# Entry to a self attention: norm, bias product, projection and rotation in another order and on other engines

### What is the reference?

```python
x = x + xattn(layernorm(x), ctx)            # 16 heads of 16
x = x + attn(layernorm(x))                  # 16 heads of 64, rotary
x = x + ffn(layernorm(x))                   # 64 experts, top 8, and 2 shared ones

def attn(x):
    qkv = x @ qkv_w + qkv_b                 # 256 -> 3 * 1024
    q, k = rope(q, k)                       # t0*cos - t1*sin, t1*cos + t0*sin
    a = softmax(q @ k.T / 8)                # within each row of the batch
    return (a @ v) @ out_w + out_b
```

### What does the change do?

On VectorE the first norm comes right behind the first additions of the cross attention, and the last batch's `take` after it; the copy of the last probabilities that VectorE did goes to ScalarE. On TensorE tile 0 is transposed and projected ahead of output projections 5 to 7; the bias product moves behind the values of tile 0, and the second projection out of the first step, ahead of tile 0's head transposes. The transposes wait for the next tile's low half at the thirteenth of 16 instead of the first. Three of the four pieces of the first two rotations go to GpSimd, where it was two. The operands of the bias product get buffers of their own.

```diff
-        bva_hi, bva_lo = ([u, w[:].rearrange("p k c -> p (k c)").rearrange("p (j c) -> p j c", c=P)]
-                          for u, w in ((bva_rest[0][:], cT_hi), (bva_rest[1][:], cT_lo)))
+        bva_hi, bva_lo = ([sb(f"bva_{n}{i}", [P, 4, P], F32R, stack=x1)[:] for i in range(2)] for n in ("hi", "lo"))
...
# GpSimd
                     pool.wait_ge(s["rope_ready"], i * 2 + 1)
+                    if len(pieces) < QKC and n == 1:
+                        pool.wait_ge(s["qkT_ps"], c + 1)
...
-            rotate(0, range(QKC // 2))
+            rotate(0, range(QKC - 1))
             pool.wait_ge(s["bout_ready"], 1)
             add_bias(0)
-            rotate(1, range(QKC // 2))
+            rotate(1, range(QKC - 1))
# ScalarE
-            def probs_t(b):
-
+            def probs_t(b, both=False):
+                if both:
+                    act.wait_ge(s["pT_ps"], b * 2 + 1)
+                    nc.scalar.activation(probsT[:, 2:4].rearrange("p g c k -> p (g c k)"), ps[:, 5], ACT.Copy).then_inc(s["pT_dve"], 1)
...
             def tile_step(t, par, first=False, nxt=True, nxt2=True):
-                heads_t(t)
                 if first:
                     norm_std(2, TT)
                     load_table(ACT.Exp)
+                heads_t(t)
# VectorE
-            def rope(n, c):
+            def rope(n, c, rotated=False):
                 dve.wait_ge(s["qk_ps"], n * QKC + c + 1)
+                if rotated:
+                    dve.wait_ge(s["rot_ready"], n * QKC)
...
                     for c in range(QKC):
-                        rope(t + 1, c)
+                        rope(t + 1, c, first)
                 if first:
-                    for c in range(QKC // 2, QKC):
-                        rotate(1, c)
+                    dve.wait_ge(s["qkT_ps"], QKC)
+                    rotate(1, QKC - 1)
+                    tile_lo(t + 2)
                 below_max(t)
                 if not first:
                     mixed_lo(t - 1)
                 if first:
-                    tile_lo(t + 2)
                     probabilities(t)
...
-            first_norm(0, lambda: (probs_t(B - 1), add_cross(2), take(B - 1)))
-            for t in range(3, 6):
+            first_norm(0, lambda: (add_cross(2), add_cross(3)))
+            take(B - 1)
+            tile_lo(0)
+            add_cross(4)
+            dve.wait_ge(s["rope_in"], 48)
+            dve.wait_ge(s["rb_step"], 2 * QKC * CH // WC)
+            first_norm(1, lambda: rope(0, 0))
+            for c in range(1, QKC):
+                rope(0, c)
+            add_cross(5)
+            rotate(0, QKC - 1)
+            for t in (6, 7):
                 add_cross(t)
-            dve.wait_ge(s["rope_in"], 48)
+            tile_lo(1)
             dve.wait_ge(s["bva_ps"], 1)
-            nc.vector.tensor_tensor(bout[:], ps[:, 5, 0:D], bout[:], ALU.add).then_inc(s["bout_ready"], 1)
-            tile_lo(0)
-            first_norm(1)
-            add_cross(6)
-            add_cross(7)
-            for c in range(QKC):
-                rope(0, c)
-            dve.wait_ge(s["rb_step"], 2 * QKC * CH // WC)
-            for c in range(QKC // 2, QKC):
-                rotate(0, c)
-            tile_lo(1)
+            nc.vector.tensor_tensor(bout[:], ps[:, 4, 0:D], bout[:], ALU.add).then_inc(s["bout_ready"], 1)
# TensorE
             mix(B - 1, 1)
-            pe.wait_ge(s["probs_ready"], B * NG)
-            project_out(4)
-            project_out(5)
-            pe.wait_ge(s["wsplit_lo"], B)
-            pe.wait_ge(s["bva_ready"], 2)
-            for j in range(HP):
-                ins = parts(ps[:, 5, 0:D], (bva_hi[j // 4][:, j % 4], wout_hi[:, j]), (bva_lo[j // 4][:, j % 4], wout_lo[:, j]), j == 0, j == HP - 1)
-            ins.then_inc(s["bva_ps"], 1)
-            for t in (6, 7):
-                pe.wait_ge(s["x1_ready"], t - 1)
-                project_out(t)
...
             def heads_t(t, first):
                 pe.wait_ge(s["rot_ready"], t * QKC + QKC)
-                pe.wait_ge(s["xtT_ready"], min(t + 2, TT) if isinstance(t, int) else t + 2)
                 if not first:
                     pe.wait_ge(s["sc_ready"], t)
                 for j in range(2 * HP):
+                    if j == 12:
+                        pe.wait_ge(s["xtT_ready"], min(t + 2, TT) if isinstance(t, int) else t + 2)
...
                 heads_t(t, first)
-                if nxt:
+                if nxt and not first:
                     project_first(t + 1, isinstance(t, int) and t < 2)
                 head_scores(t)
...
-            pe.wait_ge(s["bout_ready"], 1)
             tile_t(0, 0)
+            pe.wait_ge(s["probs_ready"], B * NG)
+            project_out(4)
             project_first(0, True)
+            for t in range(5, TT):
+                if t >= 6:
+                    pe.wait_ge(s["x1_ready"], t - 1)
+                project_out(t)
             for i in range(VC):
                 project_values(0, i)
             tile_t(1, 1)
+            pe.wait_ge(s["wsplit_lo"], B)
+            pe.wait_ge(s["bva_ready"], 2)
+            pe.wait_ge(s["attn_ready"], B)
+            for j in range(HP):
+                ins = parts(ps[:, 4, 0:D], (bva_hi[j // 4][:, j % 4], wout_hi[:, j]), (bva_lo[j // 4][:, j % 4], wout_lo[:, j]), j == 0, j == HP - 1)
+            ins.then_inc(s["bva_ps"], 1)
+            project_first(1, True)
+            pe.wait_ge(s["x1_ready"], TT)
+            pe.wait_ge(s["bout_ready"], 1)
             tile_step(0, 0, first=True)
```

More of the change, by code:

```diff
@@ L116, in perceiver @@
         qd = [sb(f"qd{i}", [P, KD, HG, S], stack=x1) for i in range(2)]
-        bva_rest = [sb(f"bva_rest{i}", [P, 4, P], F32R, stack=x1) for i in range(2)]
-        bva_hi, bva_lo = ([u, w[:].rearrange("p k c -> p (k c)").rearrange("p (j c) -> p j c", c=P)]
-                          for u, w in ((bva_rest[0][:], cT_hi), (bva_rest[1][:], cT_lo)))
         nmax = sb("nmax", [P, NG], stack=x1)
@@ L482, in rotate @@
                     pool.wait_ge(s["rope_ready"], i * 2 + 1)
+                    if len(pieces) < QKC and n == 1:
+                        pool.wait_ge(s["qkT_ps"], c + 1)
                     nc.gpsimd.tensor_tensor(rot[:, c], rcos[:, c], rbias[:, c], ALU.add).then_inc(s["rot_half"], 1)
                     pool.wait_ge(s["rope_ready"], i * 2 + 2)
-                    pool.wait_ge(s["rot_half"], n * QKC // 2 + c + 1 if len(pieces) < QKC else i + 1 - QKC)
+                    pool.wait_ge(s["rot_half"], n * (QKC - 1) + c + 1 if len(pieces) < QKC else i - 1)
                     nc.gpsimd.tensor_tensor(rot[:, c], rot[:, c], rsin[:, c], ALU.add).then_inc(s["rot_ready"], 1)
@@ L616, in step @@
                     values(b + 1, 1 - par)
-                probs_t(b)
+                probs_t(b, last)
                 if ctx and not last:
@@ L980, in rotate @@
                 nc.vector.tensor_tensor(rot[:, c], rcos[:, c], rbias[:, c], ALU.add).then_inc(s["rot_first"], 1)
-                dve.wait_ge(s["rot_first"], n * QKC // 2 + c - QKC // 2 + 1)
+                dve.wait_ge(s["rot_first"], n + 1)
                 nc.vector.tensor_tensor(rot[:, c], rot[:, c], rsin[:, c], ALU.add).then_inc(s["rot_ready"], 1)
@@ L1421, in project_first @@
                             pe.wait_ge(s["x1_ready"], 4)
+                        elif isinstance(n, int) and n == 1:
+                            pe.wait_ge(s["va_ready"], VC)
                         elif not early:
```

### What does the profiler show before the change?

The page is one execution under the profiler, slowest core; times in us unless marked ns, Lnnn a source line. Parts: engine busy times, 40 slices in busy tenths (PEclk is TensorE's granted clock), DMA queues, the critical chain, the costliest instruction groups (busy, mean ns, idle before and its releaser), DMA issues.

```text
span 671.5 us, 13327 instructions
## 1 busy us (share of the span) xinstructions
PE 620.8 (92%) x4260; PEld 522.9 (78%) x4260; DVE 499.4 (74%) x931; ACT 345.5 (51%) x780; POOL 365.4 (54%) x393
## 2 busy tenths in 40 slices
PE   5998998999898889789999988999999999999997
PEld 4877877877777778678888877878888888888885
DVE  6578777877878898897777787747477777777773
ACT  4666666666666663253344356366444444444441
POOL 3444233433446583336666568027777777777950
PEclk9899999999999999989999999879999999999999
DMA  6221112112121100200000001001795555555501
GB/s 209 104 69 50 55 47 62 53 41 68 49 55 47 45 10 1 79 0 1 1 1 0 1 17 40 9 1 47 164 208 142 142 144 143 140 144 141 132 1 62
DMA packets 37820, 45.77 MB, mean 68 GB/s; under 512 B 6218, under 2 KB 29348, under 8 KB 37668
## 3 DMA queue, kind: packets, MB, share of 16 engines
q1 hardware_dynamic: 37796, 45.46, 25.7%
HBM read 44.14 MB, written 1.31 MB: 68 GB/s over the span
## 4 chain that ended last, share of the span: by engine, by line
PE 72%; DVE 16%; issue 7%; ACT 3%; DVEq 1%; DMA 1%
PE ps L1220 20%; PE ps L1221 18%; PE ps L1222 18%; PE ps L1315 4%; PE ps L1288 3%; DVE cT_lo L858 3%; PE ps L1257 2%; ACT sc L684 2%; PE ps L1436 2%; PE ps L1446 1%; DVE nmax L866 1%; DVE rsin L975 1%; DVE probs L881 1%; DVE rcos L970 1%; DVE oT_lo L1011 1%
## 5 line engine op out<-in xcount | busy, mean ns | idle before, releaser
L1150 DVE TENSOR_TENSOR h_lo<-hid,h_hi 128x512 fp32r<-128x512 f32 x80 | 72.5, 945 | 62.4 <-ACT h_hi L776 62.4
L495 POOL TENSOR_TENSOR w_hi<-w_raw,ones 128x256 fp32r<-128x256 f32 x80 | 76.4, 954 | 72.4 <-PE ps L1222 72.4
L776 ACT ACTIVATE h_hi<-hid 128x512 fp32r<-128x512 f32 x80 | 46.3, 624 | 80.9 <-PE ps L1222 78.6
L497 POOL TENSOR_TENSOR w_lo<-w_raw,w_hi 128x256 fp32r<-128x256 f32 x80 | 83.7, 1046 | 6.2
L390 POOL TENSOR_TENSOR qd<-q,halfmask 128x256 f32<-128x256 f32 x32 | 23.4, 731 | 115.3 <-PE ps L1288 95.5
L1166 DVE TENSOR_TENSOR hid<-hid,cwb 128x512 f32<-128x512 f32 x64 | 71.9, 1161 | 0.8 <-ACT hid L766 0.6
L766 ACT ACTIVATE hid<-ps,hbias 128x512 f32<-128x512 f32 x80 | 55.1, 689 | 33.5 <-PE ps L1222 30.8
L1220 PE MATMUL ps<-xT_hi,w_hi 128*128 128x512 f32 x160 | 64.0, 400 | 3.9 <-ACT sc L684 3.1
L599 ACT ACTIVATE probs<-ps,nmax 128x257 f32<-128x257 f32 x128 | 59.1, 474 | 15.5 <-DVE nmax L866 15.5
L483 POOL TENSOR_TENSOR rot<-rcos,rbias 128x512 f32<-128x512 f32 x28 | 36.0, 1287 | 54.4 <-DVE rcos L970 54.4
L1221 PE MATMUL ps<-xT_lo,w_hi 128*128 128x512 f32 x160 | 63.9, 400 | 0.0
(11 more groups left out here) (214 smaller groups left out, 1745.6 us busy)
## 6 DMA issues: line engine op xcount, KB each, us to landing
cwb<-cw_scratch SPq DMA_DIRECT2D x64, 256.0 KB, 3.9
c_raw<-in_ctx SPq DMA_DIRECT2D x32, 256.0 KB, 2.6
w_raw<-in_L_ffn_w SPq DMA_DIRECT2D x64, 128.0 KB, 3.5
wraw<-in_L_attn_qkv_w SPq DMA_DIRECT2D x24, 128.0 KB, 2.1
w_raw<-in_L_ffn_sw SPq DMA_DIRECT2D x16, 128.0 KB, 2.5
resid<-in_x SPq DMA_DIRECT2D x2, 512.0 KB, 4.1
w_raw<-in_L_attn_qkv_b SPq DMA_DIRECT2D x1, 1024.0 KB, 5.0
wraw<-in_L_attn_out_w SPq DMA_DIRECT2D x8, 128.0 KB, 2.0
```

The source lines that it names most:

```text
L495: nc.gpsimd.tensor_tensor(hi, raw, one, ALU.mult).then_inc(s["ffn_hi_ready"], 1)
L497: return nc.gpsimd.tensor_tensor(lo, raw, f32(hi), ALU.subtract)
L776: nc.scalar.activation(h_hi[par][:, i * HT:(i + 1) * HT], hid[par][:, i * HT:(i + 1) * HT], ACT.Copy)\
L1150: nc.vector.tensor_tensor(h_lo[par][:, cols], hid[par][:, cols], f32(h_hi[par][:, cols]), ALU.subtract)\
```

### How fast was the old version?

| what | value |
|---|---|
| median of 3 runs | 672.45 us (672.03 to 674.12) |
| profiled execution, its own time | 673.26 us |
| its span in the profile | 671.5 us |
| mean granted clock of TensorE | 0.986 |
| TensorE busy | 620.8 us, 92% |
| VectorE busy | 499.4 us, 74% |
| ScalarE busy | 345.5 us, 51% |
| GpSimd busy | 365.4 us, 54% |
| chain that ended last | PE 72%, DVE 16%, issue 7%, ACT 3% |

### What was predicted before the run?

The prediction took TensorE's idle spots and clock to bound the kernel. Tile 0's mix was to come 1.5 us sooner, 1.2 us after new waits, giving 671.2 us, range 669.4 to 673.4.

### What happened to the run time?

The kernel needs nearly the same time, 0.29% more.

| | before | changed |
|---|---|---|
| median | 672.03 us (20 runs) | 674.29 us (20 runs) |
| lowest to highest | 669.04 to 674.44 us | 671.43 to 675.41 us |
| ratio, 95% interval | | 1.0029 (1.0016 to 1.0042) |
| profiled execution, its own time | 673.26 us | 671.65 us |
| its span | 671.5 us | 669.8 us |

What follows compares the result with a forecast made beforehand.

Steps and rivals of the forecast that it cites:

- The 0.8 us wait for the copies of the transposed heads: Between tile 0's head transposes and scores: moving the second projection away uncovers ScalarE's copies, opening about 0.8 us of wait.
- a wait ahead of the mix that VectorE sets: Ahead of tile 0's mix: TensorE waits about 3 us for VectorE, losing most of its lead.
- the two large waits ahead of the head transposes: TensorE between 250 and 305 us: 2.5 us before tile 0's transposes, 2.0 us before tile 1's; work moves into them.
- TensorE's way to tile 0's scores: First projection about 5 us earlier, other work moved behind it; tile 0's scores start near 289 instead of 290.3 us.
- the sum: Chain from tile 0's scores through VectorE to its mix: 1.5 us gained, 1.2 us after new waits.
- all new waits: Behind tile 0's mix: a little taken off the 1.5 us gain, leaving 1.2 us.
- From the scores to the four small transposes: Tile 0's scores start near 289 us; VectorE ends its four small transposes near 302 instead of 302.4 us.
- From the end of the transposes to the mix: VectorE still owes one norm and four rope pieces, about 5.2 us, before tile 0's mix near 307.2 us.
- its lead: TensorE's lead over VectorE ahead of tile 0's mix: about 4 us, mostly lost in waiting for VectorE.
- the baseline, the 308.7 us: Start of tile 0's mix in the kernel before, 308.7 us; forecast near 307.2 us after the change.
- the low clock that the prediction named as the way to a slower kernel: Behind tile 0's mix: about half clock for some 4 us costs 2 us, giving about 673.2 us; chance of slower 0.14.

### Why the prediction failed

**What made it slower.** VectorE's order of work. The changed kernel adds tile 5's cross attention only behind all four rope pieces of tile 0 (a rope piece is VectorE's two products, with cosine and sine, on 512 columns of queries and keys). TensorE stands 2.4 us for that addition, ahead of its last output projection, with all that follows behind. With the one addition moved forward by two pieces the kernel took 670.5 us instead of 674.5. A second place costs as well: VectorE waits 1.8 us for ScalarE's copy that the third tile's low half is made from, with nothing else to do, ahead of a softmax whose scores are there. With that low half put behind the maximum, as it was before the change, the kernel took 672.2 us, and with both edits 668.5 us, 2.1 us under the moved addition alone on the same chip. With both in, the rest of the change brings more than was hoped for: 4.0 us under the runs of the kernel before on the same chip (672.4 us).

**The clock.** Of the 4.0 us of the first place, the traces show 1.9 us as plain delay and 1.5 us as a low clock; the rest is not attributed. The same wait of 2.4 us stood in four profiles, two of the changed kernel and two of its variants. Behind it the granted clock read between 0.50 and 0.70 over two stretches of 2 us in three of them, which is 1.2 GHz for most of that time, and 1.00 in one. The Trainium skill, TensorE: Matmul & The Clock Gate, section "What's actually happening", says that the monitor of the clock runs freely and isn't reset when a kernel starts; by that rule one and the same wait can be hit in one execution and missed in the next. The traces agree: three of four were hit. 25 of 32 executions of the changed kernel read a mean clock of 0.986 or 0.987; of 56 executions of the kernel before, 22 read 0.987 or less, 23 0.988 to 0.990, and 11 0.995 or more.

**Step by step.** The times below count from the last normalisation of the cross attention's probabilities, a VectorE instruction that both kernels share; the mix is that of tile 0, its probabilities times its values. The changed kernel has a better profile (671.65 us, the clock up in this stretch) and one of its common execution (673.88 us, the clock low at 274 us). That idle spots of TensorE and its clock bound the kernel here was right. The 0.8 us wait for the copies of the transposed heads came as forecast, as did a wait ahead of the mix that VectorE sets (2.2 us, where about 3 was forecast), and the two large waits ahead of the head transposes went from 4.5 to 1.5 us.

The step that failed first is TensorE's way to tile 0's scores, which were to start 1.3 us sooner (289 instead of 290.3 us). They started 31.3 us behind the normalisation before. In the changed kernel it is 30.8 us in its better profile, 0.5 sooner, and 32.3 us in the common one, 1.0 later. The wait of 2.4 us for tile 5's addition is no term of the sum, which took off 0.3 us for all new waits. With the addition moved forward the scores start at 28.9 us.

The steps behind it were nearly right. From the scores to the four small transposes the sum has about 10.2 us (289 to 302 us, less the 2.85 us that they take), and it measured 10.4 us in both profiles, against 9.3 before. From the end of the transposes to the mix 5.2 us was forecast and 5.3 measured. So the transposes start 41.2 and 42.7 us behind the normalisation, where they started 40.6 us behind before: 0.6 or 2.1 us later, not 0.4 sooner. TensorE starts tile 1's scores, its last work ahead of the mix, 2.6 us sooner than before in the better profile and 1.1 us sooner in the common one; its lead was taken as about 4 us.

By the rows of the trace, part of that 2.4 us wait comes from the rotation that the change moves to GpSimd. Two of the second norm's steps on one column each ran to 0.75 and 1.20 us beside it, ahead of the addition, where all such steps of the second norm took 0.16 us before. From these rows an estimate is 1.6 us of the 2.4. No run changed that alone, so how VectorE's order and GpSimd's work share the wait isn't shown; that the order alone removes it is.

The second step is the baseline, the 308.7 us from which the mix was to come 1.5 us sooner. That time in the kernel before, 49.7 behind the normalisation, held a low clock at 298 us: the head transposes took 2.98 us there and 1.94 us for tile 0. VectorE's rope pieces, from 302.8 us at 0.6 us each, would have ended near 307.6, so an execution of before without it starts the mix about 48.7 us behind the normalisation. That is an estimate; the kernel before was profiled twice, and the second time the clock fell behind both of its waits and the mix came at 51.1 us. Against the estimate the changed kernel loses 0.7 us in its better profile (49.3) and 2.2 us in the common one (50.9). The medians differ by 2.3 us, which fits, since from the mix to the end the four profiles of the two kernels agree (362.6 to 362.8 us).

The third is the low clock that the prediction named as the way to a slower kernel. It was to fall behind the wait ahead of the mix, cost 2 us and bring the kernel to 673.2 us. The direction was right and the place was not: behind that wait the clock stayed up in all three profiles that have it at 2.2 us, and the loss, 1.5 us, came about 35 us earlier. The upper end of the range, 673.4 us, left no room for a low clock and a late chain together.

**What stays open.** With the idle TensorE ahead of the mix given useless work, the kernel took 672.6 us, 1.9 less, though the mix didn't move; the clock was up more often in those runs, and why isn't shown. Nor is it shown by a profile which low stretch the common execution of the kernel before lacks.

### What carries over to other kernels?

When work moves ahead of a wait, walk the order of the engine that ends the new wait, one instruction after another, with the durations that it has beside its neighbour's work: here one addition of 0.4 us, two rope pieces too late in VectorE's program, took back the whole gain (674.5 us with it there, 670.5 with it moved, 672.4 before the change). Before a trace serves as a baseline, look at the granted clock in the stretch in question, and subtract from a common event rather than from the span's start. A single profile can be of a rare execution; its own time beside the median says so.

### What did the runs show of the hardware?

A clock lost in one place costs what hangs on it there. The stretch at 274 us in the changed kernel cost 1.5 us (49.34 and 50.86 us to the mix), the one at 298 us in the kernel before about 1.0 us by the estimate above, since VectorE was nearly as late. The entry to the experts has another: from the mix of tile 0 to the end it was 362.6 us where the clock was low near 440 us (the changed kernel, both profiles), and 360.2 us where it stayed up (the variant with tile 5's addition moved). One stretch of 2 us of each, first the changed kernel's common execution, then that variant's, which is 3 us ahead:

```profile
440.00:442.00 2.00, 2.00 (x6) 1.52 (x6) 1.02 (x2) 1.61 (x3) 0.00 (x0) 0.50 0.00 0
```

```profile
436.00:438.00 2.00, 1.86 (x8) 1.58 (x9) 0.78 (x2) 1.94 (x4) 0.00 (x0) 1.00 0.00 0
```

A step on one column can take longer than one on 512 (1.20 us against 0.68 us for a rope product). In the common execution of the changed kernel VectorE's small steps of the second norm stand beside GpSimd's rotation so (VectorE first, then GpSimd):

```profile
267.69 0.75 DVE L838 TENSOR_TENSOR nwt<-rstd 128x1 f32<-128x1 f32 x1
268.47 0.16 DVE L840 SCALAR_TENSOR_TENSOR nwt<-nwt,vare 128x1 f32<-128x1 f32 x1
268.67 1.20 DVE L842 SCALAR_TENSOR_TENSOR rstd<-nwt,rstd 128x1 f32<-128x1 f32 x1
```

```profile
267.13 1.29 POOL L482 TENSOR_TENSOR rot<-rcos,rbias 128x512 f32<-128x512 f32 x1 [1.30 <-DVE rcos L973]
268.57 1.29 POOL L485 TENSOR_TENSOR rot<-rot,rsin 128x512 f32<-128x512 f32 x1
```

The first long one ends with the GpSimd operation that was running (268.4 us), the second with the next (269.9 us), and the 0.16 us one starts in the gap between them. In the kernel before, with GpSimd idle, the last of these steps is short:

```profile
272.11 0.16 DVE L841 SCALAR_TENSOR_TENSOR rstd<-nwt,rstd 128x1 f32<-128x1 f32 x1
```

The Trainium skill, SBUF — State Buffer, section "SBUF: two separate sides", says that VectorE, with two SBUF inputs, and GpSimd hold their shared pair of ports in turn, each for a whole instruction. The trace agrees: the ends match to 0.02 us. Rotation moved to GpSimd isn't free for VectorE: here it lengthened two of its steps by 0.6 and 1.0 us.
